# Turning the first two attention tiles on VectorE in 32x32 blocks, with the value bias folded in early

## The diff under test

For tiles 0 and 1, VectorE now turns ScalarE's copy of the value sums itself, in blocks of 32 by 32 (BLOCKS), divides, and turns the quotients back (NORM), as for tiles 2 and 3. BLOCKS stands in the step of the former SUMS, NORM in that of TURN. TensorE's transposes for them are gone. The value bias is multiplied by the output weights in one early matmul; ScalarE copies the product out, and GpSimd adds it to the row of biases that goes into the residual. The bias addition of tiles 0 and 1 and the bias matmuls of tiles 2 and 3 are gone.

```diff
--- before.py
+++ after.py
@@ -90,7 +90,7 @@
 O_BANK = 7
 AHEAD = 7
 VSTEP = AHEAD + LT + 1
-SUMS, TURN, OUT, BLOCKS, NORM = range(5)
+OUT, BLOCKS, NORM = range(3)
 
 LATE = 2
 
@@ -101,7 +101,7 @@
     for lt in range(LT):
         done = VSTEP + 2 * LT * lt + LT
         if lt < LATE:
-            ev += [(done, SUMS, lt), (done + 1, TURN, lt), (done + 2, OUT, lt)]
+            ev += [(done, BLOCKS, lt), (done + 1, NORM, lt), (done + 2, OUT, lt)]
         else:
             ev += [(done - 1, BLOCKS, lt), (done, NORM, lt), (done + 1, OUT, lt)]
     return ev
@@ -207,11 +207,11 @@
         prob = sb("prob", [P, 2, LT, P // BQ, NH, BQ])
         osb = sb("osb", [P, L])
         rden = sb("rden", [P, NH])
-        onorm = sb("onorm", [P, LT, NH // LT, D])
 
         oblk = sb("oblk", [P, LT * (P // 32), 32])
         onblk = sb("onblk", [P, P // 32, LT, D])
         bvb = sb("bvb", [P, P])
+        bvo = sb("bvo", [P, H])
         oT = sb("oT", [P, P])
         mcol = sb("mcol", [P, NCH, 2, 2, GC // 2], F16)
         mrow = sb("mrow", [GC, 2, 2 * P], F16)
@@ -244,6 +244,7 @@
         a_full, a_free, b_full, e_done = sem("a_full"), sem("a_free"), sem("b_full"), sem("e_done")
         p_done, o_free, s_rec = sem("p_done"), sem("o_free"), sem("s_rec")
         p_half, c_blk, c_norm, c_oT, c_bvb = sem("p_half"), sem("c_blk"), sem("c_norm"), sem("c_oT"), sem("c_bvb")
+        b_full0, c_bvo = sem("b_full0"), sem("c_bvo")
         w_full, w_free, o_full, o_ev = sem("w_full"), sem("w_free"), sem("o_full"), sem("o_ev")
         c_idle = sem("c_idle")
         r_full, g_step, d_out = sem("r_full"), sem("g_step"), sem("d_out")
@@ -263,7 +264,7 @@
 
         def n_out(i):
 
-            return 3 * min(i + 1, LATE) + max(i + 1 - LATE, 0)
+            return i + 1
 
         def value_bank(lt, h):
 
@@ -377,6 +378,9 @@
                     if n == NCH - 1:
                         pool.wait_ge(c_xn, LT)
                         pool.wait_ge(c_rows, 1)
+                        pool.wait_ge(c_bvo, 1)
+                        nc.gpsimd.tensor_tensor(rows[:], rows[:], bvo[:], ALU.add).then_inc(c_rows, 1)
+                        pool.wait_ge(c_rows, 2)
                         nc.gpsimd.tensor_tensor(base[:], base[:], rows[:].unsqueeze(1).broadcast_to([P, LT, H]), ALU.add).then_inc(c_base, 1)
                     if n > 3:
                         spread_heads(nc.gpsimd.tensor_tensor, n).then_inc(c_bd, 1)
@@ -513,10 +517,11 @@
                     if n == 0:
                         if lt > LATE:
 
-                            pe.wait_ge(c_blk, lt - LATE)
+                            pe.wait_ge(c_blk, lt)
                             pe.wait_ge(a_free, 2 * NPAIR)
                             pe.wait_ge(w_free, NCH)
                         elif lt:
+                            pe.wait_ge(o_free, lt)
                             pe.wait_ge(o_ev, n_out(lt - 1))
                         else:
                             pe.wait_ge(a_free, last_user((O_BANK,), NPAIR) + 1)
@@ -549,32 +554,18 @@
                         nc.tensor.matmul(to[:, slice(n * P, (n + 1) * P) if n < LT - 1 else out_cols(n)], gT[:, n % 2 * P:(n % 2 + 1) * P], lw[:, o:o + H],
                                          start=(n in (0, LT - 1)), stop=(n < 2), skip_group_check=True)
 
-                    if what == SUMS:
-                        pe.wait_ge(o_free, i + 1)
-                        for qd in range(4):
-                            m = nc.tensor.transpose(to[:, qd * P:(qd + 1) * P], osb[:, qd * P:(qd + 1) * P], ident)
-                        m.then_inc(o_full, 1)
-                    if what == TURN:
-                        pe.wait_ge(o_ev, 3 * i + 1)
-                        nc.tensor.transpose(to[:, 0:P], onorm[:].rearrange("p r a d -> p (r a d)"), ident).then_inc(o_full, 1)
-                    if what == NORM:
+                    if what == NORM and i >= LATE:
                         if i == LATE:
 
                             pe.wait_ge(a_free, 2 * NPAIR)
                             pe.wait_ge(w_free, NCH)
                             pe.wait_ge(g_step, NG)
-                            pe.wait_ge(c_bvb, 1)
                             for n in range(LT - 1):
                                 mlp(n)
                         else:
                             mlp(i)
-
-                        nc.tensor.matmul(to[:, out_cols(i)], bvb[:], lw[:, L_WO:L_WO + H], start=False, stop=False, skip_group_check=True)
                     if what == OUT:
-                        if i < LATE:
-                            pe.wait_ge(o_ev, 3 * i + 2)
-                        else:
-                            pe.wait_ge(c_oT, i - LATE + 1)
+                        pe.wait_ge(c_oT, i + 1)
                         nc.tensor.matmul(to[:, out_cols(i)], oT[:], lw[:, L_WO:L_WO + H], start=(i < LATE), stop=True,
                                          skip_group_check=True).then_inc(o_full, 1)
 
@@ -645,6 +636,7 @@
                         pe.wait_ge(d_kst, 16 * 6)
                         pe.wait_ge(d_qbd, 16 * NQDMA)
                         pe.wait_ge(c_v, 1)
+                        pe.wait_ge(c_bvo, 1)
                         pe.wait_ge(c_bqc, 4)
 
                     if i == 2 * LT:
@@ -682,6 +674,9 @@
                                                  start=(n == 0), stop=True, skip_group_check=True)
                         if k == 4:
                             m.then_inc(v_full, 1)
+                            pe.wait_ge(c_bqc, 2)
+                            pe.wait_ge(c_bvb, 1)
+                            nc.tensor.matmul(ps_b[:, 1, 0:H], bvb[:], lw[:, L_WO:L_WO + H], start=True, stop=True).then_inc(b_full0, 1)
                     for step, what, n in EVENTS:
                         if step == k:
                             event(what, n)
@@ -729,18 +724,10 @@
 
                 def event(what, i):
                     to = out_bank(i)
-                    if what == SUMS:
-                        dve.wait_ge(o_full, 3 * i + 1)
-                        sums = to.rearrange("p (h i) -> p h i", h=NH)
-                        nc.vector.reciprocal(rden[:], sums[:, :, D]).then_inc(s_rec, 1)
-                        dve.wait_ge(s_rec, i + 1)
-                        shape = [P, NH // LT, LT, D]
-                        nc.vector.tensor_tensor(onorm[:].rearrange("p r a d -> p a r d"), sums[:, :, 0:D].rearrange("p (a r) d -> p a r d", r=LT),
-                                                rden[:].rearrange("p (a r) -> p a r", r=LT).unsqueeze(3).broadcast_to(shape), ALU.mult).then_inc(o_ev, 1)
-                    if what == TURN:
-                        dve.wait_ge(o_full, 3 * i + 2)
-                        nc.vector.tensor_scalar(oT[:], to[:, 0:P], col(COL_BV), None, ALU.add).then_inc(o_ev, 1)
-                    if what == BLOCKS:
+                    if what == BLOCKS and i < LATE:
+                        dve.wait_ge(o_free, i + 1)
+                        nc.vector.transpose(oblk[:].rearrange("p b c -> p (b c)"), osb[:]).then_inc(c_blk, 1)
+                    if what == BLOCKS and i >= LATE:
 
                         halves = 1 if i < LT - 1 else 2
                         for n in range(halves):
@@ -748,13 +735,13 @@
                             w = L // halves
                             nc.vector.transpose(oblk[:].rearrange("p b c -> p (b c)")[:, n * w:(n + 1) * w], ps[:, 2 if n else O_BANK, 0:w]).then_inc(c_blk, 1)
                     if what == NORM:
-                        dve.wait_ge(c_blk, 1 if i < LT - 1 else 3)
+                        dve.wait_ge(c_blk, i + 1 if i < LT - 1 else i + 2)
                         nc.vector.reciprocal(rden[:], oblk[:, :, D]).then_inc(s_rec, 1)
                         dve.wait_ge(s_rec, i + 1)
                         shape = [P, LT, P // 32, D]
                         nc.vector.tensor_tensor(onblk[:].rearrange("p b a d -> p a b d"), oblk[:, :, 0:D].rearrange("p (a b) d -> p a b d", a=LT),
                                                 rden[:].rearrange("p (a b) -> p a b", a=LT).unsqueeze(3).broadcast_to(shape), ALU.mult).then_inc(c_norm, 1)
-                        dve.wait_ge(c_norm, i - LATE + 1)
+                        dve.wait_ge(c_norm, i + 1)
                         nc.vector.transpose(oT[:], onblk[:].rearrange("p b a d -> p (b a d)")).then_inc(c_oT, 1)
                     if what == OUT:
                         dve.wait_ge(o_full, n_out(i))
@@ -887,13 +874,15 @@
                     mlp_relu(k)
                 act.wait_ge(v_full, 1)
                 nc.scalar.copy(vrow[:, :, :, 0:D], ps_b[:, 0].rearrange("p (n h d) -> p n h d", n=LT, h=NH)).then_inc(c_v, 1)
+                act.wait_ge(b_full0, 1)
+                nc.scalar.copy(bvo[:], ps_b[:, 1, 0:H]).then_inc(c_bvo, 1)
                 for k in range(RELU0 // 2, RELU0):
                     mlp_relu(k)
 
                 def take_sums(lt):
                     act.wait_ge(p_done, LT * (lt + 1))
                     if lt:
```

(2 more changed lines are left out.)

## The program it belongs to

```python
xn = layernorm(x)
q, k, v = (heads(xn @ W.T + b) for W, b in ((Wq, bq), (Wk, bk), (Wv, bv)))
dist = clip(arange(L)[None] - arange(L)[:, None], -64, 8) + 64
s = (q @ k.T + einsum('hld,lrd->hlr', q, dist_emb[dist])) / sqrt(8)
attn = (softmax(s) @ v).reshape(L, 128) @ Wo.T + bo
h = relu((xn @ Win + bin_)[..., None] * W1 + b1)
ffn = (einsum('tmh,mh->tm', h, W2) + b2) @ Wout + bout
out = x + attn + ffn
```

## Where the time went without the edit

| what | value |
|---|---|
| time, median of 3 runs | 87.16 us (86.1 to 87.36) |
| profiled execution, slowest core: span | 84.2 us (all cores 82.4 to 84.2) |
| TensorE busy | 70.4 us (84%) |
| VectorE busy | 57.8 us (69%), of which 41.3 us are maximum reductions of 687 ns |
| ScalarE busy | 52.5 us (62%) |
| GpSimd busy | 53.0 us (63%) |
| chain that ended last | PE 40%, POOL 21%, DVE 13%, issue 13% |
| L555, transposes of tiles 0 and 1 | 8, mean 281 ns |
| L572, bias matmuls of tiles 2 and 3 | 4, mean 275 ns |

### One profiled run, no edit

The page is one execution under the profiler, slowest core; times in us unless marked ns, Lnnn a source line. Parts: engine busy times, 40 slices in busy tenths (PEclk is TensorE's granted clock), DMA queues, the critical chain, the costliest instruction groups (busy, mean ns, idle before and its releaser), DMA issues.

```text
span 84.2 us, 4126 instructions; the slowest of 8 cores (82.4 to 84.2 us)
## 1 busy us (share of the span) xinstructions
PE 70.4 (84%) x1659; PEld 47.1 (56%) x1659; DVE 57.8 (69%) x121; ACT 52.5 (62%) x71; POOL 53.0 (63%) x57
## 2 busy tenths in 40 slices
PE   2995987879558989999888899998899999889930
PEld 1332455344235776677656667675666778568710
DVE  3467579997968967687798767779976665302350
ACT  2446897199939397593686759448465469694000
POOL 5949379999999999999999923999800000000000
PEclk9999999999995599999999999999999999999998
DMA  0957023677122000000000000000000000000301
GB/s 0 203 131 201 12 70 114 147 190 173 46 75 69 9 0 8 1 8 0 9 0 0 8 1 8 0 8 4 8 0 9 0 0 9 0 0 8 89 4 35
DMA packets 4162, 3.49 MB, mean 41 GB/s; under 512 B 816, under 2 KB 4016, under 8 KB 4144
## 3 DMA queue, kind: packets, MB, share of 16 engines
q1 hardware_dynamic: 2976, 2.38, 11.6%
q10 hardware_dynamic: 1168, 0.85, 3.7%
HBM read 2.23 MB, written 0.98 MB: 38 GB/s over the span
## 4 chain that ended last, share of the span: by engine, by line
PE 40%; POOL 21%; DVE 13%; issue 13%; DMA 5%; ACT 3%; SPq 1%; DVEq 1%; ACTq 0%; POOLq 0%
POOL bq L300 14%; PE ps L526 13%; PE ps L428 7%; POOL bd L293 7%; DVE mcol L820 5%; PE ps L446 4%; PE ps L493 4%; PE ps L481 3%; DMA base<-x 3%; DVE mrow L727 3%; PE ps L506 3%; PE ps L578 2%; DMA qbd<-mrow 2%; PE ps L598 1%; PE ps L593 1%
## 5 line engine op out<-in xcount | busy, mean ns | idle before, releaser
L820 DVE TENSOR_REDUCE mcol<-ps 128x1 f16<-128x512 f32 x64 | 41.3, 687 | 10.0 <-PE ps L446 9.7
L912 ACT ACTIVATE prob<-ps 128x1024 f32<-128x1024 f32 x32 | 32.2, 1023 | 16.5 <-PE ps L506 10.8
L526 PE MATMUL ps<-prob,vrow 128*16 128x128 f32 x512 | 17.0, 273 | 0.2
L300 POOL TENSOR_TENSOR bq<-bqc,m4h 128x512 f16<-128x512 f16 x16 | 16.2, 1041 | 0.1
L428 PE MATMUL ps<-kh,bd 64*128 64x24 f16 (+32 forms) x126 | 13.0, 282 | 3.5 <-DVE mcol L820 2.6
L526 PEld LDWEIGHTS ps<-prob,vrow 128*16 128x16 f32 x512 | 12.4, 97 | 1.6 <-issue 0.6
L394 POOL TENSOR_TENSOR relu<-relu 128x1024 f32<-128x1024 f32 (+2 forms) x6 | 8.7, 1450 | 0.9
L390 POOL TENSOR_TENSOR relu<-relu,lw 128x2048 f32<-128x2048 f32 x2 | 7.2, 3606 | 2.9 <-ACT relu L881 2.9
L481 PE MATMUL ps<-qbd,kst 64*128 64x128 f16 x144 | 7.2, 223 | 2.2 <-POOL bq L300 1.2
L293 POOL TENSOR_TENSOR bd<-qnh,m8h 128x512 f16<-128x512 f16 x8 | 8.2, 1041 | 1.2 <-ACT qnh L850 1.2
L881 ACT ACTIVATE relu<-s_in,lw 128x256 f32<-128x256 f32 x16 | 8.9, 591 | 0.0
(11 more groups left out here) (90 smaller groups left out, 69.8 us busy)
## 6 DMA issues: line engine op xcount, KB each, us to landing
lw<-late SPq DMA_DIRECT2D x1, 440.0 KB, 4.8
qbd<-q_heads_hi SPq DMA_DIRECT2D x8, 32.0 KB
kst<-keys_hi ACTq DMA_DIRECT2D x4, 64.0 KB, 2.8
qbd<-mrow SPq DMA_DIRECT2D x16, 1.0 KB
out<-base SPq DMA_DIRECT2D x4, 64.0 KB, 1.6
traw<-toep_raw SPq DMA_DIRECT2D x1, 224.0 KB, 3.0
ew<-early SPq DMA_DIRECT2D x1, 203.5 KB, 4.4
kst<-keys_hi SPq DMA_DIRECT2D x4, 48.0 KB, 2.1
```

The lines of the kernel that those rows point to most:

```text
L300: return op(to[:, b0:b1], frm.unsqueeze(3).broadcast_to(shape), m4h[:].unsqueeze(1).unsqueeze(1).broadcast_to(shape), ALU.mult)
L526: m = nc.tensor.matmul(ps[32 * (h % 4):32 * (h % 4) + VW, bank, at:at + P], vrow[:, rt, h], prob[:, lt % 2, rt, :, h], start=(n == 0 and f ...
L820: nc.vector.tensor_reduce(mcol[:, k // GC, u % 2, s, u // 2:u // 2 + 1], ps[:, PLAN["max", 2 * k + n][0]], AX_X, ALU.max, negate=True).the ...
L912: nc.scalar.activation(dst, src, ACT.Exp, scale=SCALE).then_inc(e_done, 1)
```

## A guess before measuring

TensorE and VectorE hand PSUM banks to each other, VectorE being tighter. About 0.8 us for each of two tiles gave 87.16 + 1.6 = 88.8, less a little for TensorE's lighter load: 88.7 us, range 86.9 to 89.6.

## Measured

Slower: a run takes 3.6% more time than it did.

The changed kernel took 90.91 us (median of 4 runs, 89.81 to 92.08), the kernel before 86.72 us (4 runs, 86.1 to 87.36). The ratio is 1.036, with a 95% interval of 1.025 to 1.047: slower by 3.6%, some 3.1 us, where the two medians are 4.2 us apart.
The page of the slowest core, core 4: its span, the busy time by engine, and TensorE's granted clock in 40 slices.

The account below looks back on a forecast made before the run.

Parts of the forecast that it names:

- Reciprocal, scaling and second transpose take 72.45 - 71.39 = 1.06 us: Turn of tiles 0 and 1 on VectorE, behind the maximum reductions: 1.06 us where the bias addition took 0.34.
- the longer work of VectorE: Tiles 0 and 1: output matmul, next reductions, banks and scores start about 0.8 us later; two tiles give 1.6 us.
- The first transpose: 128x512 on VectorE, 0.72 us from PSUM: fits between one step's reductions, ending near 40.8, and the next at 41.72.
- The four TensorE transposes: Removed, 0.63 us from 39.67: no gain, as the next scores of that step wait for VectorE anyway.
- The bias matmuls at the end: Removed for the last two tiles: no gain, as the last output matmul waits 1.23 us for VectorE.
- The early bias fold: Small matmul, copy and GpSimd addition at the start: about no cost, beside or behind GpSimd's spreading that TensorE needs.
- The way to a faster kernel: Reductions catch up in TensorE-limited value steps; 0.63 + 0.3 us per tile come off, about 85.4 us; over 2% faster: 0.06.

## Review

### Why the prediction was wrong

**Direction.** "Slower" was right: the kernel went from 86.72 to 90.91 us. The size was not: 88.7 us was forecast, with 89.6 us as the upper end. The forecast was a loss of 1.5 us or 1.8%, with an outcome within 2% as the likeliest; the ratio says 3.6%, and the two medians are 4.2 us apart.

**The main cause of the measured loss.** The scaling on VectorE of tile 0, a multiplication of 128x128 that now has both inputs in SBUF, was held until GpSimd's running 3.6 us multiplication had ended. It took 0.98 to 2.59 us on the eight cores instead of 0.29, and TensorE waited up to 3.3 us for it. With the reciprocals put in PSUM, so that only one input lies in SBUF, the scaling took 0.29 us under the same GpSimd instruction and the kernel 89.24 us; with the operands left alone and GpSimd started later, it took 0.29 us as well and the kernel 89.01 us. The kernel before took 87.21 us on their chip, and the ratios are 1.014 (0.991 to 1.036) and 1.019 (1.009 to 1.029). By the times alone that is not well apart from the changed kernel's 1.036 (1.025 to 1.047); the stages tell them apart. The stage from ScalarE's copy of tile 0's sums to that of tile 1's took 14.85 us before, 18.05 in the changed kernel, and 15.5 in both of these. Of the 3.2 us lost there, 2.5 are the hold and what followed from it. The old kernel escaped this because its scaling read the sums from PSUM: it took 0.29 us at 41.05 us, while GpSimd's multiplication ran from 39.95 to 43.56.

The Trainium skill, in "SBUF — State Buffer", section "Who interferes with whom", says that a VectorE instruction with two SBUF inputs contends with a GpSimd instruction that reads SBUF, through a read interface that they share. The same page of the Trainium skill, in its section "Summary: rules for kernel authors", says that the second of the two to issue blocks until the first has finished. The trace agrees: the scaling ended 0.15 us after GpSimd's instruction on all eight cores, 2.59 us after its own start where it came early and 0.98 us where it came late.

**The step that failed.** "Reciprocal, scaling and second transpose take 72.45 - 71.39 = 1.06 us" was read from tile 2's turn, and the longer work of VectorE was put at 0.8 us per tile from it. By 71 us, GpSimd had done its last work (its last instruction ended near 61.2 us). At tile 0 GpSimd is busy all the time, and the same three instructions took 45.25 - 41.89 = 3.36 us on core 4. The duration was right for the instructions and wrong for the place: the scaling alone took 2.59 us there in place of 0.29. The clue was in the diff: the scaling's input moved from PSUM to SBUF, and GpSimd was at work in that window.

**A term that was missing.** Nothing in the sum was for TensorE's clock. After TensorE's wait of 1.7 to 3.3 us the granted clock fell to half on all eight cores (0.50 from 46 to 50 us on core 4), and the stage was 0.55 to 1.68 us longer than the hold explains. With idle matmuls put into the wait, the clock stayed at 1.00 there on seven of eight cores, and on these the difference went to zero; the kernel still took 91.4 us, as tile 1's scaling was now held too (1.33 to 1.40 us). The slowest core of the changed kernel lost another 1.0 us to a second stretch of half clock at 64 us. The Trainium skill, in "TensorE: Matmul & The Clock Gate", section "What's actually happening", says that a gate sets this clock by how busy TensorE has been; the filled wait agrees with that. It is not the whole account: with the reciprocals in PSUM and the output matmul one step later, four cores had half clock in the same stage without such a wait.

**The chain on VectorE.** About 0.8 us per tile was forecast for the longer work of VectorE, 1.6 in all. Without the hold the stage of tile 0 is 0.67 us longer than before and that of tile 1 0.53, so 1.2 us in all. That it is VectorE's occupancy was right: from the reductions ahead of tile 0's turn to those behind it VectorE took 1.51 us before and 2.19 without the hold. With the output matmul also moved one step later, TensorE waited for a bank instead and four cores needed 15.5 us for the stage again; the other four, with half clock, 16.4 to 16.8.

**What was counted as free.** The first transpose took 0.69 us and fitted between two steps' reductions (39.68 to 40.37 us, the next from 40.69), as forecast. The four TensorE transposes gave nothing back, as forecast: TensorE waited longer for the next bank that a reduction frees (0.73 us on core 4, 0.41 before). The bias matmuls at the end gave nothing either: the last stage took 14.4 us, before 14.45. The early bias fold, put at about nothing, took 86.83 us done alone on the kernel before, beside 86.78, with a ratio of 1.0075 (1.0004 to 1.0147); its stages show some tenths of a microsecond at most, the ratio allows up to 1.3 us.

**The other side.** The way to a faster kernel, in which TensorE's saved 0.93 us per tile come off, was not seen in any run. Its sum was also a little off: 87.16 - 1.86 is 85.3 us, not 85.4.

**What stays open.** Why TensorE's clock falls on some cores and not on others where there is no long wait. In the execution traced with GpSimd's multiplications cut into four pieces each (90.35 us) it took back much of the gain, with half clock on six cores in tile 0's stage, and with the later output matmul (89.67 us) it cost four cores 0.8 to 1.3 us. One traced execution of each does not say whether that belongs to the kernel. How much the early bias fold costs is open too.

### What to carry to other kernels

Before an operand is moved from PSUM to SBUF on VectorE, look at what GpSimd does at that moment: an instruction with two inputs in SBUF may last as long as GpSimd's running one. A duration may only be carried from one stage to another if the other engines do the same there. Either putting one input in PSUM or moving GpSimd's instruction took the hold away, and a long wait of TensorE may have to be charged with the slower clock behind it: here 0.55 to 1.68 us on every core.

### What was not expected of the hardware

- VectorE's record of a held instruction shows no wait: the 2.59 us of the scaling count as busy. A mean that is far from the shortest of its group (0.29 us in three of four tiles) is the sign of it.
- VectorE's instructions with one SBUF input were not held. With the output matmul a step later, the 128x512 transpose ran from 41.16 us under GpSimd's multiplication from 41.04 and took 0.69 us; the reciprocal took 0.24 us under it in the changed kernel.
- The hold depends on hundredths of a microsecond. Tile 1's scaling took 0.29 us on all cores in the changed kernel, where it started in the 0.14 us between two GpSimd instructions. With idle matmuls in TensorE's waits it started 0.02 to 0.08 us after the second of the two on seven of eight cores, and took 1.33 to 1.40 us.
- A stretch of half clock of 3.4 us cost 0.55 to 1.26 us wherever it fell into the stage between ScalarE's copies of tiles 0 and 1, in 17 of 48 core timelines of six kernels; the 28 without any kept to the sum of the other terms within 0.1 us.
